# In the first edge sweep of a two-layer graph network, a quarter of the blocks use a built adjacency in place of gathered rows

## What was changed

In sweep one the blocks are taken in turns of 16, 25 turns and a rest of four. The first 12 blocks of a turn are gathered as before. For the last 4 (16 chunks of 128 edges, each with a window of 8 destinations) no row is gathered: per chunk VectorE makes two one-hot matrices (low 7 bits of the source, 128x128; high bits and destination with the weight, 128x392), TensorE multiplies them into an adjacency of 128x392, ScalarE copies it to SBUF, and 49 products over all node tiles multiply the adjacency of all 16 chunks with the table, which now also stays in SBUF (`g_res`). The lookups are placed in the first 8 blocks of the turn (two each), the 49 products in the next 6; the result is turned and VectorE adds it in 16 windows of 8. Every block keeps its radial network.

With it come other changes: the four products of a gathered block no longer add up in one place in PSUM but go to four groups of 32 partitions, and the turning product sums the four (`stacked`, 128 rows in place of 32); the edges of a block are laid out by chunk; edge attributes are streamed in groups of four blocks; degrees are counted in one column per block and added up in PSUM with one-hot products, once in four blocks; a sweep has 404 blocks in place of 408 (the five empty ones become one); preparation computes the windows of 8 and the codes of the sources. Sweep two keeps its gathers and products.

```diff
+MACRO = 16
+QUADS = MACRO // SLOTS
+DENSE = 4
+GATHERED = MACRO - DENSE
...
+LAST_SB = SB - TURNS * MACRO
...
+CHUNKS = DENSE * J
+ALL_CHUNKS = TURNS * CHUNKS
+WD = 8
...
+NTILES = -(-N // P)
...
+        self.g_res = self.big[:, 2 * NPAD:4 * NPAD].rearrange("p (t f) -> p t f", f=D)
...
+        self.dense_a = self.work[:, :].rearrange("p (t n) -> p t n", t=NTILES)
...
+        hidden, sums = m.ps[0][:, 0:2 * P], m.ps[1][:, 0:D]
+        looked_up = [m.ps[2 + b][:, 0:NTILES * WD] for b in range(2)]
+        dense, denseT = m.ps[4][:, 0:D], m.ps[4][:, D:2 * D].rearrange("p (k n) -> p k n", k=2)
+        deg, count = m.ps[5][0:HI, 0:P], m.ps[0][:, 2 * P:2 * P + 1]
+        radial = [m.ps[6 + b][:, 2 * W:2 * W + J] for b in range(2)]
+        sumsT = [m.ps[7 - b][:, 0:2 * W] for b in range(2)]
+        build_slots = CHUNKS // 2
+        main_slots = range(build_slots, MACRO - 2)
+        main_at = [NTILES * k // len(main_slots) for k in range(len(main_slots) + 1)]
...
+            def step(r, i, u):
+                if padded(i, u) or not gathered(i, u):
                     return
...
+            def look_up(r, i, c):
+                pe.wait_ge(lookup_ready, chunk_of(r, i, c) + 1)
+                pe.wait_ge(a_sb, chunk_of(r, i, c) + 1)
+                pe.sem_inc(mark_pe, 1)
+                nc.tensor.matmul(looked_up[c % 2], m.dense_lo[:, c % 2, :], m.dense_sel[:, c % 2, :],
+                                 start=True, stop=True).then_inc(build_ready, 1)
+            def multiply(r, i, tiles):
+                if tiles[0] == 0:
+                    pe.wait_ge(a_sb, chunk_of(r, i, CHUNKS) + 2)
+                    pe.wait_ge(dense_out, r * TURNS + i + 1)
+                    pe.wait_ge(dense_added, chunk_of(r, i, 0) + 1)
+                    pe.sem_inc(mark_pe, 1)
+                for t in tiles:
+                    last = nc.tensor.matmul(dense, m.dense_a[:, t, :], m.g_res[:, t, :], start=(t == 0), stop=(t == NTILES - 1))
+                if tiles[-1] == NTILES - 1:
+                    last.then_inc(main_ready, 1)
+            def turn_dense(r, i):
+                pe.wait_ge(dense_out, r * TURNS + i + 2)
+                pe.sem_inc(mark_pe, 1)
+                for k in range(2):
+                    last = nc.tensor.transpose(denseT[:, k, :], m.dense_sb[:, P * k:P * (k + 1)], m.ident[:, :])
+                last.then_inc(denseT_ready, 1)
...
+            def step(r, i, u):
...
+                pe.wait_ge(hid_sb, g + SLOTS)
+                pe.sem_inc(mark_pe, 1)
+                for k in range(2):
+                    last = nc.tensor.matmul(hidden[:, P * k:P * (k + 1)], m.fc1[0:J * EMB, P * k:P * (k + 1)],
+                                            m.emb[0:J * EMB, q % 2, P * a:P * (a + 1)], start=True, stop=True)
+                last.then_inc(hid_ready, 1)
+                pe.wait_ge(sel_ready, g + 1)
+                pe.sem_inc(mark_pe, 1)
+                if gathered(i, u):
...
+                        pe.wait_ge(rows_landed[a], 16 * J * landed_blocks(r, i, u))
...
+                    for j in range(J):
+                        last = nc.tensor.matmul(sums[W * j:W * (j + 1)], m.sel0[:, b, j, :], m.rows[:, a, j, :],
+                                                start=True, stop=True)
+                    last.then_inc(sums_ready, 1)
+                if not last_turn(i):
+                    if u < build_slots:
+                        look_up(r, i, 2 * u)
+                        look_up(r, i, 2 * u + 1)
+                    elif u in main_slots:
+                        multiply(r, i, range(*main_at[u - build_slots:u - build_slots + 2]))
+                pe.wait_ge(hid_sb, g + SLOTS + 1)
+                pe.wait_ge(rad_sb, g + 1)
+                pe.wait_ge(added, run_of(r, i, u if gathered(i, u) else GATHERED) + 2)
+                pe.sem_inc(mark_pe, 1)
+                for j in range(J):
+                    last = nc.tensor.matmul(count[W * a:W * (a + 1)], m.maskb[:, b, j, :], m.ones_b[:, 0:1],
+                                            start=(j == 0), stop=(j == J - 1))
+                last.then_inc(count_ready, 1)
+                for k in range(2):
+                    last = nc.tensor.matmul(radial[b][:, 2 * k:2 * k + 2], m.hid[:, b, k, :], m.fc2[:, :],
+                                            start=True, stop=True)
+                last.then_inc(rad_ready, 1)
+                if gathered(i, u):
+                    pe.wait_ge(rad_sb, g + 2)
+                    pe.wait_ge(sums_sb, run + SLOTS + 1)
+                    pe.sem_inc(mark_pe, 1)
+                    for k in range(2):
+                        last = nc.tensor.matmul(sumsT[b][:, W * k:W * (k + 1)], m.agg_sb0[:, b, P * k:P * (k + 1)],
+                                                m.stacked[:, :], start=True, stop=True)
+                    last.then_inc(sumsT_ready, 1)
+                elif u == MACRO - 2:
+                    turn_dense(r, i)
...
+            def step(r, i, u):
+                b = u % 2
+                act.wait_ge(hid_ready, sb_of(r, i, u) + 1)
+                nc.scalar.activation(m.hid[:, b, :, :], hidden.rearrange("p (q e) -> p q e", q=2), ACT.Silu,
+                                     scale=EMB ** -0.5).then_inc(hid_sb, 1)
+                if gathered(i, u):
+                    act.wait_ge(sums_ready, run_of(r, i, u) + 1 + SLOTS)
+                    nc.scalar.activation(m.agg_sb0[:, b, :], sums, ACT.Copy).then_inc(sums_sb, 1)
...
+                if u < build_slots:
+                    for c in (2 * u, 2 * u + 1):
+                        act.wait_ge(build_ready, chunk_of(r, i, c) + 3)
+                        act.sem_inc(mark_a, 1)
+                        nc.scalar.activation(m.dense_a[:, :, WD * c:WD * (c + 1)],
+                                             looked_up[c % 2].rearrange("p (t n) -> p t n", n=WD), ACT.Copy).then_inc(a_sb, 1)
+                if u == MACRO - 2:
+                    act.wait_ge(main_ready, r * TURNS + i + 1)
+                    act.sem_inc(mark_a, 1)
+                    nc.scalar.activation(m.dense_sb, dense, ACT.Copy).then_inc(dense_out, 1)
...
+            def look_up(r, i, c):
+                dve.wait_ge(build_ready, chunk_of(r, i, c) + 1)
+                dve.sem_inc(mark_d, 1)
+                nc.vector.tensor_scalar(m.dense_lo[:, c % 2, :], m.iota_p[:, :], m.cols[:, 0, c:c + 1], None, ALU.is_equal)
+                nc.vector.tensor_scalar(m.dense_sel[:, c % 2, :], m.iota_d[:, :], m.cols[:, 1, c:c + 1], m.cols[:, 2, c:c + 1],
+                                        ALU.is_equal, ALU.mult).then_inc(lookup_ready, 1)
+            def add_dense(r, i, chunks):
...
+                for c, base in zip(chunks, bases):
+                    dve.wait_ge(dense_added, chunk_of(r, i, c) + 1)
+                    window = m.agg3[:, 0:2, bass.ds(base, WD)]
+                    nc.vector.tensor_tensor(window, window, denseT[:, :, WD * c:WD * (c + 1)], ALU.add).then_inc(dense_added, 1)
...
+            def degrees(r, i, q):
...
+                nc.vector.tensor_scalar(m.deg_lo[:, :], m.iota_p[:, :], m.window_at[:, 1, q:q + 1], None, ALU.is_equal)
+                nc.vector.tensor_scalar(m.deg_hi[:, :], m.iota_p[:, 0:HI], m.window_at[:, 0, q:q + 1], None,
+                                        ALU.is_equal).then_inc(deg_hot, 1)
+                dve.wait_ge(deg_hot, group + 1)
+                dve.wait_ge(count_ready, sb_of(r, i, SLOTS * q + SLOTS - 1) + 1)
+                nc.vector.tensor_tensor(m.deg_hiw[:, :], m.deg_hi[:, :], count.to_broadcast([P, HI]),
+                                        ALU.mult).then_inc(deg_sel, 1)
+            def step(r, i, u):
...
+                if gathered(i, u):
+                    base = dve.value_load(m.base_i[0:1, bass.ds(t, 1)], min_val=0, max_val=NPAD - W)
+                if u < build_slots and not last_turn(i):
+                    look_up(r, i, 2 * u)
+                    look_up(r, i, 2 * u + 1)
+                select(t + 1, 1 - b, g + 1, gathered(i, (u + 1) % MACRO))
+                if a == SLOTS - 1:
+                    degrees(r, i, q)
...
+                if gathered(i, u):
+                    dve.wait_ge(added, run + 2)
+                    dve.wait_ge(dense_added, chunk_of(r, i, 0) + 1)
+                    dve.wait_ge(sumsT_ready, run + 1)
+                    window = m.agg3[:, 0:2, bass.ds(base, W)]
+                    nc.vector.tensor_tensor(window, window, sumsT[b].rearrange("p (k n) -> p k n", n=W),
+                                            ALU.add).then_inc(added, 1)
+                elif u >= MACRO - 2:
+                    if u == MACRO - 2:
+                        dve.wait_ge(denseT_ready, r * TURNS + i + 1)
+                        dve.wait_ge(added, run_of(r, i, GATHERED) + 2)
+                        dve.sem_inc(mark_d, 1)
+                    half = CHUNKS // 2
+                    add_dense(r, i, range(half * (u - MACRO + 2), half * (u - MACRO + 3)))
```

(179 more changed lines are left out.)

484 lines of the change are left out of this document (313 added, 171 removed).

## What the kernel has to compute

```python
deg = jnp.maximum(jax.ops.segment_sum(jnp.ones(dst.shape, jnp.float32), dst, num_segments=6250), 1.0)
h = jnp.maximum(_layernorm(x, axis=-1), 0.0)
# layer 0
agg = jax.ops.segment_sum(edge_weight[:, None] * h[src], dst, num_segments=N)
y = agg + eps_weight * h
hid = jax.nn.relu(_batchnorm(y @ w1.T, gamma1, beta1))
...
# layer 1, for every edge
h = jax.nn.silu(edge_len_emb @ fc_w1 / np.float32(np.sqrt(10.0))) * np.float32(SILU_NORM)
msg_rad = h @ fc_w2 / np.float32(np.sqrt(64.0))
messages = msg_ang * msg_rad
agg = jax.ops.segment_sum(messages, edge_dst, num_segments=node_in.shape[0])
```

## The kernel as it stood

| | |
|---|---|
| time, median of 3 runs | 4413.5 us (4411.3 to 4419.52) |
| the profiled execution | 4414.49 us, span 4412.7 us |
| busy in the span | TensorE 3342.2 us (76%), GpSimd 3143.2 us (71%), VectorE 1179.3 us, ScalarE 716.1 us |
| in the stretch 200 to 2000 us, all of it sweep one | TensorE 1553.42 us of 1800, GpSimd 1362.20 us, VectorE 364.05 us, ScalarE 327.71 us, granted TensorE clock 0.80 |
| indirect DMAs | 1612 in each sweep |

### Its profile

How to read it: one execution, slowest core, us unless ns; L and a number is a source line. 1 busy time by engine, 2 the same in 40 slices (tenths; PEclk the granted TensorE clock), 3 DMA queues, 4 the chain that set the end, 5 groups by cost and what they waited for, 6 DMA issues and landing times. The chain is left out here.

```text
span 4412.7 us, 60377 instructions
## 1 busy us (share of the span) xinstructions
PE 3342.2 (76%) x14986; PEld 2130.1 (48%) x14986; DVE 1179.3 (27%) x3804; ACT 716.1 (16%) x1969; POOL 3143.2 (71%) x3274
## 2 busy tenths in 40 slices
PE   6888888888888888888746666666666666666668
PEld 5454454544444444545424444444444444444447
DVE  6122122212122122212462222222222222222223
ACT  5111111111111111111250000000000000000000
POOL 3777777777777777777237777777777777777771
PEclk9778778778788777877868888888887878788789
DMA  7333333333333333333443333333333333333335
GB/s 242 108 109 110 109 110 109 109 109 109 109 109 109 110 109 110 109 110 109 130 138 104 105 104 105 104 105 104 105 104 105 104 104 105 103 105 105 104 104 146
DMA packets 246354, 496.01 MB, mean 112 GB/s; under 512 B 86095, under 2 KB 137185, under 8 KB 246201
## 3 DMA queue, kind: packets, MB, share of 16 engines
q0 software_dynamic: 154752, 422.78, 32.3%
q1 hardware_dynamic: 84942, 66.54, 5.1%
q10 hardware_dynamic: 6636, 6.40, 0.4%
HBM read 462.83 MB, written 32.67 MB: 112 GB/s over the span
## 5 line engine op out<-in xcount | busy, mean ns | idle before, releaser
L581 POOL DMA_INDIRECT rows<-h_tab,idx x1612 | 1543.8, 958 | 496.7 <-issue 434.6
L581 POOL DMA_INDIRECT rows<-g_tab,idx x1612 | 1529.5, 949 | 493.4 <-issue 422.4
L611 PE MATMUL bank<-rows,sel 128*128 128x256 f32 x3264 | 1105.1, 498 | 409.6 <-DMA rows<-h_tab,idx 402.7
L611 PE MATMUL bank<-rows,big 128*32 128x256 f32 x3264 | 1084.7, 493 | 261.4 <-DMA rows<-g_tab,idx 220.7
L611 PEld LDWEIGHTS bank<-rows,sel 128*128 128x128 f32 x3264 | 776.5, 249 | 628.6 <-issue 493.9
L611 PEld LDWEIGHTS bank<-rows,big 128*32 128x32 f32 x3264 | 409.5, 136 | 753.5 <-issue 605.2
L637 PE MATMUL bank<-ident,agg_sb 128*128 128x128 f32 x1632 | 277.9, 297 | 277.5 <-ACT agg_sb L657 277.5
L637 PEld LDWEIGHTS bank<-ident,agg_sb 128*128 128x128 f32 x1632 | 185.0, 149 | 475.0 <-issue 475.0
L699 DVE TENSOR_TENSOR coef<-big,bank 128x16 f32 x408 | 69.8, 171 | 1250.1 <-PE bank L618 1250.1
L656 ACT ACTIVATE agg_sb<-bank 128x64 f32<-128x64 f32 x408 | 91.0, 223 | 1856.1 <-PE bank L611 1856.1
L710 DVE TENSOR_TENSOR big<-big,bank 128x32 f32 x408 | 76.8, 188 | 1173.1 <-PE bank L637 1173.1
(11 more groups left out here) (99 smaller groups left out, 1419.2 us busy)
## 6 DMA issues: line engine op xcount, KB each, us to landing
rows<-g_tab,idx POOLq DMA_INDIRECT x1612
rows<-h_tab,idx POOLq DMA_INDIRECT x1612, 2.7
big<-in_emb_rows SPq DMA_DIRECT2D x102, 80.0 KB
xh_tab<-rows SPq DMA_DIRECT2D x25, 256.0 KB, 2.2
g_tab<-rows SPq DMA_DIRECT2D x25, 256.0 KB, 2.5
big<-xh_tab SPq DMA_DIRECT2D x5, 1280.0 KB, 13.9
x_tab<-rows SPq DMA_DIRECT2D x25, 256.0 KB, 2.1
h_tab<-rows SPq DMA_DIRECT2D x25, 256.0 KB, 2.2
```

Source lines behind the costliest of these rows:

```text
L581: pool.indirect_dma_start(out=m.rows[:, a, j, :], out_offset=None, in_=table, in_offset=bass.IndirectOffsetOnAxis(ap=m.idx[:, h, J * a + j ...
L611: last = nc.tensor.matmul(sums[b], sel, m.rows[:, a, j, :], start=(j == 0), stop=(j == J - 1))
```

## Timing with the edit

Slower: a run takes 12.2% more time than it did.

The changed kernel takes 4949.8 us, the median of 4 runs (4945.47 to 4964.48), against 4413.06 us before: a ratio of 1.1219, 95% interval 1.1193 to 1.1245. It is 12% slower; 4305 us was forecast, and the range ended at 4480. The profiled execution took 4950.69 us, its span is 4948.7 us.

A forecast was written before the change was run, and what follows sets the result against it. TensorE was taken to bound sweep one: 75 us of work plus 1 us of waits, 76 us a turn, 4.3 us less than before, 108 us over 25 turns, giving 4305 us, range 4150 to 4480.

The forecast's parts named there:

- the faster pace: TensorE in sweep one: an instruction of 256 columns takes 0.239 us; gathered products 1.91 us in place of 3.24.
- who would set the pace: Sweep one: GpSimd, with 4 of 16 gathered blocks taken away, needs 60.2 us a turn; TensorE becomes the longer one.
- the work at the faster pace: TensorE in a turn of sweep one: its products sum to 75 us when the four products overlap in part.
- the waits: End of a turn, where VectorE adds 16 windows before it makes the next one-hots: 1 us added.
- the four grouped products: Gathered blocks on TensorE: products into four groups of partitions overlap in part, at an estimated 1.2 us a block.
- the turning product of 128 rows: Gathered blocks on TensorE: left at 0.23 us each, as in the rows before, for twelve blocks.
- the pace itself: TensorE in sweep one: every instruction costed at 0.239 us for 256 columns.
- The other side: TensorE's turn: four products do not overlap, 83 us with no wait hidden, 4480 us; chance of slower 0.34.
- too much work at any clock: Theory of the experiments, not the prediction: the dense part overfills TensorE even with the clock near 1.0; no chance given.

## Looking back

### Why the prediction was wrong

The main cause: with a quarter of its gathers gone GpSimd is no longer the one that sets the pace of sweep one; TensorE is, and a turn of 16 blocks takes it 101.8 us, where GpSimd had needed 80.2. Of the 101.8 us it is busy for 93.1, because the 8 blocks with lookups run at a granted clock of 0.59 and take 56.9 us, where 8 blocks at the faster pace, without waits, are 8 x 4.03 = 32 us. Of the 25 us between them 5 are waits and 20 are the slower pace. The whole work of a turn at the faster pace is some 71.5 us; with the 8.7 us in which TensorE is idle that would make 80.2, no more than before, so the 21.6 us that the slower pace adds are by this estimate the whole loss. Over 25 turns the 21.6 us more make 540 us, and the kernel took 536 us more.

- **Right: who would set the pace.** It was said that GpSimd would need 60 us a turn and that TensorE would become the longer one. In 2000 us of the sweep GpSimd waited 871.5 us for TensorE to free a slot, and TensorE 6.1 us for rows in all of the sweep.
- **Nearly right, in part by luck: the work at the faster pace.** The sum was 75 us of work and 1 us of waits. From rows at the faster pace it is 32.2 us for 8 blocks with lookups, 35.0 us for the six with dense products and 8.6 us for the last two: 75.8 us. But 4.2 us of the last 8.6 are waits, so the work is some 71.5 us: it was put 3.5 us too high, and the waits in these rows 3.2 us too low. Two terms were off and cancel in part: the four grouped products were put at 1.2 us a block, an estimate that no row showed, and take 0.57 us from start to start, 7.6 us a turn less; the turning product of 128 rows was left at 0.23 us and takes 0.54, 3.7 us more.
- **Wrong: the pace itself.** The step that failed took every instruction at the faster pace (0.239 us for 256 columns) once TensorE had no gathers to wait for. In the kernel before, the clock fell after waits for gathers, and it was taken that without them it would stay up. It did for the blocks with dense products (1.00 and 0.95 in two turns) and not for those with lookups (0.61 and 0.53): in a block with lookups that had no idle time the gathered products took 1.08 us and `radial` 1.01, where 0.64 and 0.61 are the faster pace; the granted clock there was 0.50, the lower of the clock's two levels, 1.2 in place of 2.4 GHz. By the Trainium skill, "TensorE: Matmul & The Clock Gate", section "What's actually happening", activity releases the throttle of TensorE's clock; the trace agrees only in part: the dense products had the full clock or nearly, but 13 us of work without a pause, in the blocks with lookups, stayed at 0.50.
- **Missed: the change itself makes the clock fall, in two ways.** One is the grouping of the four products, with its turning product. In the form with all blocks gathered it took the granted clock of the sweep from 0.80 to 0.50, while the time moved by under 10 us (4441.5 and 4450.7 us). With the dense part in, adding the four products in one place again made 11.6 us more of work a turn and yet brought the kernel from 4949.8 to 4680.0 us, with the clock of the blocks with lookups at 0.95. The other is VectorE, whose one-hots TensorE must wait for. With the one-hots made once ahead of the sweep the kernel took 4598.7 us; that is 15.1 us a turn less for 3.0 us of waits removed, and the clock of these blocks went from 0.59 to 0.75; 12 of the 15.1 us are TensorE's own products, which ran faster. So neither is the whole reason. How the loss divides between them is not settled, for each changes the other: one place gives VectorE more time, and a faster TensorE waits more.
- **Too low: the waits.** They were put at 1 us, at the end of a turn. TensorE's waits are 8.5 us a turn, 2.4 of them for the degrees behind VectorE's window additions and 5.0 for one-hots, the longest 2.9 us each.
- **The other side was foreseen with another reason.** The slower case was 83 us a turn without overlap of the four products. They do overlap, by three times (0.64 us for 1.91). The Trainium skill, "TensorE: Matmul & The Clock Gate", section "Measured speedup vs the span model", has 2.38 times for three products of 32 columns; these rows, 2.98 times for four, agree with it. At half the clock the four still take less (1.08 us) than one after the other at the full one (1.91); what is lost is lost in the other products of the block, as in the lookups with 2.98 us in place of 1.58.
- **A rival that fell in part: too much work at any clock.** At nearly full clock, with the four products adding up in one place again, a turn is 90.5 us and the kernel 4680.0 us, slower than before; in that form it is true. In the grouped form a turn at the faster pace would be 75.8 us with the waits of its last two blocks alone, and 80.2, no gain, with all waits as they were measured; no kernel tried here reached that pace, so this stays an estimate.
- The other parts of the change (longer preparation, streamed attributes, degrees, 404 blocks) are no gain: with all blocks gathered the kernel took 4450.7 us against 4417.2, 33 us more.

### What to carry to other kernels

When a change makes TensorE the engine that sets the pace, the sum has to be taken twice, at the full clock and at half of it, and the granted clock looked up for each stage: a busy TensorE can be a slow one. Packing small products side by side shortens them and can cost more than it saves: with it the clock here fell from 0.80 to 0.50 where GpSimd set the pace, and undoing it took 270 us off the kernel in which TensorE did. Adding work as a probe tells a clock that is held down from an engine that is full, if no wait can hide the work: here, with the one-hots made ahead, two products a block cost 37 us in place of the 190 that they hold at the faster pace.

### What was not expected of the hardware

- TensorE ran at half its clock in stretches without any idle time. With two more products a block the clock of the blocks with lookups rose from 0.59 to 0.80. Two 5 us windows of the changed kernel (length, busy, granted clock, DMA share, GB/s), the first among lookups, the second among dense products:

```profile
1600.00:1605.00 5.00, 5.00 (x20) 0.50 0.18 52
...
1620.00:1625.00 5.00, 5.00 (x33) 1.00 0.30 89
```

- Removing 3.0 us of waits a turn gave 15.1 us: the clock of the blocks with lookups went from 0.59 to 0.75, and the same number of products took 12 us less.
